# Low parts of the last weights on GpSimd, reordered T4 sums, and an earlier second convolution in a LoRA and gate kernel on 8 cores

### What is the reference?

```python
x = x + einsum('bsi,boi->bso', x, weight[adapter_ids])
mask = arange(T)[None, :] < length[:, None]
y = einsum('bet,bt->be', x, mask) / length[:, None]
yc = conv1d(y, conv_w, padding=2)          # along the 512 rows
out = x + x * sigmoid(yc)[:, :, None]
```

### Which lines change?

All eight low parts of product 4's weights are made by GpSimd (`tensor_tensor`, after its last gather) instead of VectorE, and have a semaphore of their own; ScalarE rounds pair 0's units of product 4 in turn with pair 1's of product 7. VectorE takes the sums over T4 in another order. The small matmuls of `sum_last_product` are run in two groups of eight, one unit earlier, and so is the second convolution. The scaled tile 1 is written to a buffer of its own (that of product 7's high parts, after product 7) and stored but for its last two rows, where before its last 32 rows waited for the second gate; the second gate's part of it goes from ScalarE to VectorE. One of nine warming matmuls is left out.

```diff
-WARM = 9
+WARM = 8
         def wait_hi(engine, n, r, v):
-            engine.wait_ge(hi_ready, unit(n, r, v) + 1)
+            if out_of_turn(n, r):
+                engine.wait_ge(last_hi_ready, v + 1)
+            else:
+                engine.wait_ge(hi_ready, in_turn(n, r, v))
         def wait_lo(engine, n, r, v):
-            engine.wait_ge(lo_ready, unit(n, r, v) + 1)
+            if r == 4:
+                engine.wait_ge(last_lo_ready, UNITS * n + v + 1)
+            else:
+                engine.wait_ge(lo_ready, in_turn(n, r, v))
-        ACT_PARTS = [(0, 0, ALL, chunks(0, 3), False), (0, 1, EARLY, chunks(0, 3), False),
+        ACT_PARTS = [(0, 0, ALL, chunks(0, 3), False), (0, 1, ALL, chunks(0, 3), False),
                      (1, 2, ALL, chunks(0, 0), True), (1, 2, ALL, chunks(1, 1), False),
-                     (1, 3, ALL, chunks(1, 1), False), (1, 1, LATE, chunks(0, 3), False),
-                     (1, 3, ALL, chunks(0, 0), True)]
+                     (1, 3, ALL, chunks(1, 1), False), (1, 3, ALL, chunks(0, 0), True)]
         DVE_PARTS = [(1, 2, ALL, chunks(2, 2), True), (1, 2, ALL, chunks(3, 3), False),
-                     (1, 3, ALL, chunks(3, 3), False),
+                     (1, 3, ALL, chunks(3, 3), False), (1, 1, LATE, chunks(0, 3), False),
                      (1, 3, ALL, chunks(2, 2), True)]
...
             sp.wait_ge(scaled_act, 2)
-            store(sp, 1, EARLY, chunks(0, 3))
+            sp.dma_start(out[1, :P - PAD, :], tile1[:P - PAD, :]).then_inc(stored, 16)
...
+            sp.wait_ge(scaled_dve, 4)
+            store(sp, 1, slice(P - PAD, P), chunks(0, 3))
             sp.wait_ge(scaled_act, 6)
-            store(sp, 1, LATE, chunks(0, 3))
-            sp.wait_ge(scaled_act, 7)
             store(sp, 3, ALL, chunks(0, 1))
-            sp.wait_ge(scaled_dve, 4)
+            sp.wait_ge(scaled_dve, 5)
             store(sp, 3, ALL, chunks(2, 2))
...
+            for n in range(PAIRS):
+                for v in range(UNITS):
+                    wait_hi(pool, n, 4, v)
+                    nc.gpsimd.tensor_tensor(lo_at(n, 4, v), w_unit(n, "T4", v), hi_at(n, 4, v).bitcast(F32),
+                                            ALU.subtract).then_inc(last_lo_ready, 1)
...
             for v in range(UNITS):
+                w_hi(0, 4, v)
                 w_hi(1, 7, v)
-            for v in range(UNITS):
-                w_hi(0, 4, v)
...
+            act.wait_ge(unit_used, finished(1, 7))
             scale(1)
...
             lo_w(0, 7, 3)
+            add_ident(0, "T4", 0)
+            add_ident(0, "T4", 1)
...
-            lo_w(0, 4, 0)
             sum_t4(0, 3)
-            lo_w(0, 4, 1)
             sum_u3(0, 0)
             sum_u3(0, 1)
             take_off_e7(0)
-            lo_w(0, 4, 2)
-            lo_w(0, 4, 3)
-            sum_t4(0, 4)
-            lo_w(1, 4, 0)
...
+            for k in range(4, KT):
+                sum_t4(0, k)
+            for k in range(4):
+                sum_t4(1, k)
             sum_u3(1, 0)
             sum_u3(1, 1)
             take_off_e7(1)
-            lo_w(1, 4, 3)
-            sum_t4(0, 7)
-            for k in range(KT):
+            for k in range(4, KT):
                 sum_t4(1, k)
-            sum_c21(0)
             dve.wait_ge(t4_rounded, 1)
...
+            sum_c21(0)
...
+            sum_last_product(range(KT // 2))
             for v in range(UNITS):
                 tile_unit(0, 1, v)
-                if v == 1:
-                    sum_last_product()
-                elif v == 2:
+                if v == 0:
+                    sum_last_product(range(KT // 2, KT))
+                elif v == 1:
                     convolve(1)
```

More of the change, by code:

```diff
@@ L157, in lora_gate_program @@
         lo_ready = sem("lo_ready")
+        last_hi_ready = sem("last_hi_ready")
+        last_lo_ready = sem("last_lo_ready")
         unit_used = sem("unit_used")
@@ L230, in out_tile, with out_of_turn, in_turn @@
             return x1[:, t, (2 * n + c) * ROWS:(2 * n + c + 1) * ROWS]
+        def out_of_turn(n, r):
+            return (n, r) == (0, 4)
+        def in_turn(n, r, v):
+            return unit(n, r, v) + 1 - (UNITS if (n, r) == (1, 4) else 0)
         def wait_hi(engine, n, r, v):
-            engine.wait_ge(hi_ready, unit(n, r, v) + 1)
+            if out_of_turn(n, r):
+                engine.wait_ge(last_hi_ready, v + 1)
+            else:
+                engine.wait_ge(hi_ready, in_turn(n, r, v))
         def wait_lo(engine, n, r, v):
-            engine.wait_ge(lo_ready, unit(n, r, v) + 1)
+            if r == 4:
+                engine.wait_ge(last_lo_ready, UNITS * n + v + 1)
+            else:
+                engine.wait_ge(lo_ready, in_turn(n, r, v))
         def wait_block(engine, n, name, v):
@@ L266, in chunks @@
             return slice(first * ROWS, (last + 1) * ROWS)
-        ALL, EARLY, LATE = slice(0, P), slice(0, EDGE), slice(EDGE, P)
-        ACT_PARTS = [(0, 0, ALL, chunks(0, 3), False), (0, 1, EARLY, chunks(0, 3), False),
+        ALL, LATE = slice(0, P), slice(EDGE, P)
+        ACT_PARTS = [(0, 0, ALL, chunks(0, 3), False), (0, 1, ALL, chunks(0, 3), False),
                      (1, 2, ALL, chunks(0, 0), True), (1, 2, ALL, chunks(1, 1), False),
-                     (1, 3, ALL, chunks(1, 1), False), (1, 1, LATE, chunks(0, 3), False),
-                     (1, 3, ALL, chunks(0, 0), True)]
+                     (1, 3, ALL, chunks(1, 1), False), (1, 3, ALL, chunks(0, 0), True)]
         DVE_PARTS = [(1, 2, ALL, chunks(2, 2), True), (1, 2, ALL, chunks(3, 3), False),
-                     (1, 3, ALL, chunks(3, 3), False),
+                     (1, 3, ALL, chunks(3, 3), False), (1, 1, LATE, chunks(0, 3), False),
                      (1, 3, ALL, chunks(2, 2), True)]
         def operands_of(opened, t, rows, cols, from_u):
-            to = x1[rows, t, cols]
+            to = of = x1[rows, t, cols]
+            if (opened, t) == (0, 1):
+                to = tile1[:, :]
             n, at = cols.start // (2 * ROWS), cols.start % ROWS
-            of = psum[rows, U[n], t - 2, at:at + cols.stop - cols.start] if from_u else to
+            of = psum[rows, U[n], t - 2, at:at + cols.stop - cols.start] if from_u else of
             return to, of, gate1[rows, opened, t - opened:t - opened + 1]
@@ L287, in store @@
             engine.dma_start(out[t, rows, cols], x1[rows, t, cols]).then_inc(stored, 16)
+        tile1 = xs32[AREA[7][0]]
         distance = x1[:, ST - 1, :3 * P].rearrange("p (n m) -> p n m", n=3)
@@ L428, in w_hi @@
                 wait_operand(act, n, OPERAND[r], v)
-                nc.scalar.copy(hi_at(n, r, v), w_unit(n, OPERAND[r], v)).then_inc(hi_ready, 1)
+                nc.scalar.copy(hi_at(n, r, v), w_unit(n, OPERAND[r], v)
+                               ).then_inc(last_hi_ready if out_of_turn(n, r) else hi_ready, 1)
             def take_e1(n):
@@ L548, in _ @@
             open_gate(1)
-            for k in range(2, 6):
+            for k in range(2, 5):
                 scale(k)
             act.wait_ge(unit_used, finished_last(0, 1))
-            scale(6)
+            scale(5)
         @block.vector
@@ L822, in _ @@
             lo_w(0, 7, 3)
+            add_ident(0, "T4", 0)
+            add_ident(0, "T4", 1)
             lo_w(1, 7, 0)
             take_off_e6(1)
-            add_ident(0, "T4", 0)
-            add_ident(0, "T4", 1)
             dve.wait_ge(acc_read_dve, dve_read("e6_1"))
@@ L867, in _ @@
             dve.wait_ge(gate_ready, 2)
-            for k in range(3):
+            for k in range(4):
                 scale(k)
             dve.wait_ge(unit_used, finished_last(1, 1))
-            scale(3)
+            scale(4)
         @block.tensor
@@ L913, in tile_unit, with sum_last_product @@
                     mm.then_inc(unit_used, 1)
-            def sum_last_product():
+            def sum_last_product(some):
                 pe.wait_ge(t4_split, 1)
                 hi, lo = AREA[4]
-                for k in range(KT):
+                for k in some:
                     rows = slice(k * HALF + P, k * HALF + 2 * P)
@@ L925, in sum_last_product @@
                                               skip_group_check=True)
-                mm.then_inc(t4_sum_ready, 1)
+                if k == KT - 1:
+                    mm.then_inc(t4_sum_ready, 1)
             def convolve(k):
```

### Where does the old version spend its time?

How to read it: one execution, slowest core, us unless ns; L and a number is a source line. 1 busy time by engine, 2 the same in 40 slices (tenths; PEclk the granted TensorE clock), 3 DMA queues, 4 the chain that set the end, 5 groups by cost and what they waited for, 6 DMA issues and landing times.

```text
span 174.9 us, 2423 instructions; the slowest of 8 cores (171.9 to 174.9 us)
## 1 busy us (share of the span) xinstructions
PE 165.9 (95%) x726; PEld 135.7 (78%) x726; DVE 133.3 (76%) x197; ACT 88.3 (51%) x94; POOL 54.3 (31%) x51
## 2 busy tenths in 40 slices
PE   4999999999999999999999999999999999999950
PEld 3858888888888887888888888888888888789830
DVE  1058567777899689999999996948999999990310
ACT  3256354746445462579953866334269950000910
POOL 5788887082302330534335443300000000000000
PEclk9999999999999999999999999999999999999995
DMA  2899999999999999999999999999999373000396
GB/s 8 309 259 309 279 309 300 352 318 323 265 214 215 210 240 341 318 294 223 210 219 212 212 214 210 221 217 214 214 214 210 84 275 112 4 0 0 157 224 160
DMA packets 6701, 37.91 MB, mean 217 GB/s; under 512 B 1056, under 2 KB 1056, under 8 KB 2976
## 3 DMA queue, kind: packets, MB, share of 16 engines
q0 software_dynamic: 5232, 32.51, 74.6%
q1 hardware_dynamic: 1456, 5.24, 10.4%
HBM read 33.56 MB, written 4.19 MB: 216 GB/s over the span
## 4 chain that ended last, share of the span: by engine, by line
PE 95%; POOL 1%; DVE 0%; issue 0%; DVEq 0%; POOLq 0%
PE psum L879 87%; PE psum L938 4%; PE psum L942 2%; PE psum L951 1%; PE psum L922 1%; PE psum L932 1%; DVE x L680 0%; POOL column L332 0%; POOL band L330 0%; POOL taps_at L322 0%; POOL half_f L326 0%; POOL unit_f L328 0%; POOL piece_f L323 0%; DVEq L870 0%; POOLq L1002 0%
## 5 line engine op out<-in xcount | busy, mean ns | idle before, releaser
L879 PE MATMUL psum<-ring_hi,xs 128*128 128x512 f32 x400 | 99.4, 389 | 0.0
L879 PEld LDWEIGHTS psum<-ring_hi,xs 128*128 128x128 f32 x400 | 75.0, 188 | 15.5
L429 ACT CAST ring_hi<-wblk 128x1024 fp32r<-128x1024 f32 x50 | 51.4, 1050 | 50.2 <-PE psum L879 21.2
L593 DVE TENSOR_TENSOR ring_lo<-wblk,ring_hi 128x1024 fp32r<-128x1024 f32 x51 | 61.4, 1221 | 11.0 <-ACT ring_hi L429 9.5
L342 POOL DMA_INDIRECT wblk<-weight,piece_at x26 | 42.4, 1629 | 55.3 <-DVE ring_lo L593 43.6
L879 PE MATMUL psum<-ring_lo,xs 128*128 128x512 f32 x204 | 55.1, 389 | 0.0
L879 PEld LDWEIGHTS psum<-ring_lo,xs 128*128 128x128 f32 x204 | 38.2, 188 | 8.1 <-issue 0.2
L603 DVE TENSOR_TENSOR xs<-xs,xs 128x1024 fp32r<-128x1024 f32 x14 | 16.7, 1220 | 5.4 <-issue 4.9
L420 ACT CAST xs<-xs 128x1024 fp32r<-128x1024 f32 x14 | 14.5, 1047 | 6.5 <-DMA xs<-x 4.6
L879 PE MATMUL psum<-xs 128*128 128x512 f32 x60 | 14.8, 395 | 0.2 <-issue 0.2
L879 PEld LDWEIGHTS psum<-xs 128*128 128x128 f32 x60 | 11.0, 188 | 2.8 <-issue 0.6
(11 more groups left out here) (63 smaller groups left out, 63.5 us busy)
## 6 DMA issues: line engine op xcount, KB each, us to landing
xs<-x POOLq DMA_DIRECT2D x6, 512.0 KB, 19.7
out<-x SPq DMA_DIRECT2D x2, 1024.0 KB, 4.3
xs<-x SPq DMA_DIRECT2D x2, 512.0 KB, 6.1
out<-x SPq DMA_DIRECT2D x1, 768.0 KB, 4.6
out<-x SPq DMA_DIRECT2D x3, 256.0 KB, 5.8
out<-x SPq DMA_DIRECT2D x1, 512.0 KB, 7.0
wblk<-weight,piece_at POOLq DMA_INDIRECT x26, 26.5
wblk<-weight,unit_at POOLq DMA_INDIRECT x3
```

What stands on the lines that cost most here:

```text
L429: nc.scalar.copy(hi_at(n, r, v), w_unit(n, OPERAND[r], v)).then_inc(hi_ready, 1)
L593: nc.vector.tensor_tensor(lo_at(n, r, v), w_unit(n, OPERAND[r], v), hi_at(n, r, v).bitcast(F32), ALU.subtract).then_inc(lo_ready, 1)
L879: mm = nc.tensor.matmul(psum[:, acc, h, :], xs[AREA[r][x_part]][:, rows], w[:, j * ROWS:(j + 1) * ROWS], start=first and j == 0, stop=last ...
```

### How long did it take before?

| what | value |
|---|---|
| time, median of 3 runs | 176.81 us (176.02 to 177.3) |
| the profiled execution | 176.49 us; span of its slowest core (core 1) 174.9 us |
| spans of cores 0 to 7 | 174.8, 174.9, 173.4, 171.9, 172.3, 173.3, 174.5, 174.7 us |
| granted TensorE clock, mean of the cores | 0.989 to 1.000 of full speed |
| busy, core 1: TensorE / VectorE / ScalarE / GpSimd | 165.9 / 133.3 / 88.3 / 54.3 us |
| chain of waits that ended last, by engine | TensorE 95% |
| low part of a weight unit on VectorE (L593, 128 x 1024) | 1221 ns mean, 51 of them in the ring |
| identity added to the first two units of T4, pair 0 (core 1) | 0.75 us from 125.51 us on |
| last low-part matmuls of pair 1, h = 0 (core 1) | from 154.43 us on |
| TensorE busy in 8 to 16 us, cores 1 / 2 / 6 | 8.00 / 7.18 / 7.65 us |
| last matmul ends, cores 1 / 2 | 168.45 us / about 168.6 us |
| SyncE's last wait, for the stores to land | 4.9 us |

### What was predicted before the run?

TensorE was taken to bound the kernel. Core 1 was to fall by 0.7 + 0.2 + 1.6 = 2.5 us, the slowest core to give 1.9 to 2.1 us: 174.8 us predicted, range 173.4 to 176.3.

### Faster or slower?

New time over old: 1.065, so slower.

The changed kernel takes 187.51 us (median of 10 runs, 187.17 to 188.12) beside 176.02 us for the kernel before in the same runs: a ratio of 1.065 (95% interval 1.062 to 1.068). The profiled execution took 187.58 us. The spans of cores 0 to 7 are 185.7, 185.1, 185.0, 183.4, 184.7, 182.9, 185.0 and 182.6 us, against 171.9 to 174.9 us before, so all cores lose alike.

A forecast was written before the change was run, and what follows sets the result against it.

The forecast's parts named there:

- the middle of the kernel: Up to pair 1: without eight low parts VectorE finishes T4 sums near 149 us, not 156; TensorE's 0.18 us gap goes.
- The strongest way to the other side: Pair 1: beside a busy VectorE GpSimd takes 4.5 us a unit, TensorE waits about 8 us, kernel about 182 us.
- The end: After TensorE's matmuls: earlier second convolution and last store, span ending about 4.8 us after TensorE everywhere; 1.6 us on core 1.
- The start: Before the first product: one warming matmul less gives back about 0.7 us, but not on cores 2 and 6.

### Why was the prediction wrong?

Forecast were 174.8 us, in a range of 173.4 to 176.3, against 176.81 us measured before; the changed kernel took 187.51 us, 6.5% slower than before in the same runs.

- **Main cause: GpSimd's subtractions stall VectorE.** While GpSimd makes the low parts of product 4, each VectorE instruction with two operands in SBUF is held up by nearly a whole instruction of GpSimd's, about 2.1 us: a low part of product 7 takes 3.35 us instead of 1.22, a sum over T4 2.9 instead of 0.75. TensorE then waits for VectorE. With the whole change kept, but with GpSimd writing zeros by iota instructions that read nothing, those two are at 1.22 and 0.75 us again, TensorE has no wait from 125 us on, and the kernel takes 175.05 us, 0.8% under the kernel before. The Trainium skill, "SBUF — State Buffer", section "Who interferes with whom", states this rule: "A DVE instruction with two SBUF inputs contends with a GpSimd instruction that reads SBUF, not with one that only writes it". These traces agree on each part of it: two operands in SBUF are held up, a subtraction with one operand in PSUM keeps its 1.21 us, and the iotas disturb nothing.
- **The step that failed** is the one on the middle of the kernel: moving eight low parts to GpSimd was to free VectorE, so that its sums over T4 end near 149 us instead of 156. It asked only whether GpSimd would be in time (up to 3.5 us for a unit), and took VectorE's durations from the trace before as if the other engine's work left them alone. VectorE's sums ended at 165.1 us on core 0; with the iotas they ended at 151.1 us (core 1). GpSimd was in time, at 2.95 us a unit. Its first unit, with nothing of VectorE's ahead of it, took 2.41 us. The Trainium skill's "GPSIMD Engine Reference", section on elementwise work, led to an estimate of 2.25 us, and the trace agrees to within 0.2 us for GpSimd alone. The price stood on the other engine.
- **The strongest way to the other side** was a GpSimd that takes 4.5 us for each unit beside a busy VectorE, with TensorE waiting about 8 us in pair 1 for it and a time of about 182 us. It had the right two engines, but the wrong engine late: on core 0 TensorE waited 6.5 us for VectorE's low parts of product 7 and 2.0 us for VectorE to free PSUM, never for GpSimd. That these waits, too, come to some 8 us is luck. Nor did it hold the second part of the price: around and after the waits of about 3 us the granted clock reads 0.78 (144 to 154 us) and 0.71 (154 to 164 us), between its two levels of 2.4 GHz (1.0) and 1.2 GHz (0.5). From 125 us on TensorE is busy for 47.8 us with 204 matmuls, against 43.3 us with as many on core 0 before: about 4.6 us more.
- **The sum, on core 0:** some 8.3 us more idle time of TensorE from 125 us on, and about 4.6 us of slower matmuls, put the start of its last matmuls from 167.9 to 180.7 us; the end behind them got 2.0 us shorter; the span went from 174.8 to 185.7 us.
- **The end was right, and a little better.** The earlier second convolution and ScalarE's shorter list were to let the span end about 4.8 us after TensorE's last matmul on all cores. In the mean of the cores it is 3.8 us after, 4.1 us with the iotas and 5.7 us before, hidden under the loss. What each part gave is not shown; with the second convolution at its old place, the low parts back on VectorE and the old order of rounding, but tile 1 scaled and stored in the new way, the mean is 4.7 us.
- **The start was wrong.** One warming matmul less was to give 0.7 us, except on two cores. In the profiled executions the first product begins at 11.34 us in the mean of the cores with the iotas, against 11.57 us, and the last matmuls begin at 167.43 us against 167.41: nothing arrives at the end. On core 0 of the changed kernel 0.77 us are waited at 14.9 us for a rounded unit of weights; the term looked at the first operand's slack only, not at that of the next ones. What took the gain on the other cores is not shown: the first product's start differs by 1 us among the cores of one execution. Without the stall the gain is 1.2 us (175.05 against 176.22 us in the same runs) and not 2.
- **The order of rounding** (ScalarE takes pair 0's units of product 4 in turn with pair 1's of product 7) was taken to be free, without a word on it. With the iotas it is: TensorE doesn't wait. With product 4's low parts on VectorE again the kernel took 179.14 us, 1.6% slower than before: VectorE's chain is some 3 us late and TensorE waits for it. With the old order restored as well it was 0.4% faster than before (176.72 us, beside 177.42).

### What carries over to other kernels?

Before elementwise work moves from VectorE to GpSimd, list what VectorE runs meanwhile and where its operands lie: here every such instruction with two operands in SBUF paid up to nearly one whole GpSimd instruction that reads SBUF, and those on the way to TensorE are the ones to price. Smaller GpSimd instructions made each stall shorter and their number larger: with each subtraction cut in two the kernel took 187.1 us, against 187.5. What can go there safely, as far as these runs show, is work that only writes, or work that runs beside VectorE instructions that take an operand from PSUM.

### What did the runs show of the hardware?

- The two engines take turns: beside subtractions of 1024 columns a low part is held up by about 2.1 us, beside subtractions of 512 columns by 1.1 us, beside a copy (one operand) by 0.77 us where 0.97 us of the copy were left. The profile counts the stall as busy time of VectorE, with no idle time before it; a duration that differs between two instructions of the same shape is the sign.
- A gap of TensorE cost more than its length. In the kernel with product 4's low parts back on VectorE, six matmuls took 2.90 us after 2.84 us of waiting before pair 1, where they took 1.63 us after a gap of 0.18 us in the kernel before. Where GpSimd began only after VectorE's last low part of product 7, TensorE waited 13.1 us; in the ten microseconds in which that wait came to its end (at 161.4 us), the granted clock stood at 0.50:

```profile
154.00:164.00 10.00, 2.61 (x6) 2.15 (x7) 9.72 (x21) 0.09 (x1) 2.68 (x1) 0.50 0.00 0
```

- Open: whether small subtractions (128 columns, the size of an iota) would hold VectorE up as the larger ones do was not tried, nor an instruction of 1024 columns that only writes; subtractions of 512 and 1024 columns did hold it up.
